# Attention phase of a four-layer kernel: two Newton steps replaced by a third-order and a second-order one, V scaled in three parts, two operations moved

## The diff under test

Four edits. GpSimd's three second-order steps (12 instructions) become one third-order step of 6 and one second-order step of 4, with one more buffer. V is scaled in parts of 4, 4 and 8 heads instead of 8 and 8; the first two are issued where the first half was, the third where the second half was, and TensorE waits for a part at quads 0, 1 and 2. The tanh of batch 0 moves ahead of the copies of K in its slot. The third output scaling by rows moves ahead of the second V sum.

```diff
--- before.py
+++ after.py
@@ -134,7 +134,7 @@
         osq = [sb(f"osq{i}", [P, PAIRS, T]) for i in range(2)]
         squares = sb("squares", [P, T])
         OUT, QK, VS = slice(0, 32), slice(32, 96), slice(96, 128)
-        z, zx, zy, za = (sb("z" + n, [P, 128]) for n in ("", "x", "y", "a"))
+        z, zx, zy, za, zw = (sb("z" + n, [P, 128]) for n in ("", "x", "y", "a", "w"))
         r_qk = [sb(f"r_qk{i}", [P, TPB, 2, HEADS]) for i in range(3)]
         r4 = [sb(f"r4{i}", [P, TPB, HEADS]) for i in range(3)]
         key_factor = [sb(f"key_factor{i}", [P, TPB, HEADS]) for i in range(2)]
@@ -177,6 +177,7 @@
         xr = x_res[:, :].rearrange("p (a d) -> p a d", a=TILES)
         LAST = BATCH - 1
         LATE = LAST - 2
+        V_PARTS = (0, 4), (4, 8), (8, HEADS)
 
         @block.sync
         def _(sp):
@@ -264,8 +265,8 @@
             def values(Q):
 
                 b, n = Q // QUADS, Q % QUADS
-                if n % 2 == 0:
-                    pe.wait_ge(v_scaled, 2 * b + n // 2 + 1)
+                if n < len(V_PARTS):
+                    pe.wait_ge(v_scaled, len(V_PARTS) * b + n + 1)
                 if Q:
                     pe.wait_ge(ob_ready, Q)
                 for half in range(2):
@@ -539,9 +540,9 @@
                     tanh(b - 1)
                 if far:
                     keep_qk(b + 2, 0, m0)
+                    if b == 1:
+                        tanh(0)
                     keep_qk(b + 2, 1, m2)
-                if b == 1:
-                    tanh(0)
 
             for s, (w, loaded, width) in enumerate(((w_q, w_q_loaded, DK), (w_kv, w_kv_loaded, DK + DV))):
                 act.wait_ge(loaded, 16)
@@ -624,13 +625,14 @@
                 at = VS.start + t * HEADS
                 v.reduce_sum(z[:, at:at + HEADS], sq_v[:, t, :].rearrange("p (h d) -> p h d", d=DV), AX.X).then_inc(vsum_ready, 1)
 
-            def scale_v(b, half):
-
-                if half == 0:
+            def scale_v(b, n):
+
+                if n == 0:
                     dve.wait_ge(key_factor_ready, b + 1)
-                own = slice(half * HEADS // 2, (half + 1) * HEADS // 2)
+                first, end = V_PARTS[n]
+                own = slice(first, end)
                 heads = v_raw[b % 2][:, :, :].rearrange("p t (h d) -> p t h d", d=DV)[:, :, own, :]
-                v.tensor_tensor(heads, heads, key_factor[b % 2][:, :, own].unsqueeze(3).to_broadcast([P, TPB, HEADS // 2, DV]),
+                v.tensor_tensor(heads, heads, key_factor[b % 2][:, :, own].unsqueeze(3).to_broadcast([P, TPB, end - first, DV]),
                                 ALU.mult).then_inc(v_scaled, 1)
 
             def square(Q):
@@ -672,7 +674,7 @@
                 nxt, far, old = b + 1 <= LAST, b + 2 <= LAST, b > 1
                 attend(4 * b)
                 if b:
-                    scale_v(b, 1)
+                    scale_v(b, 2)
                 if far:
                     normalize_x(b + 2)
                 late = old and b - 2 >= LATE
@@ -691,12 +693,13 @@
                 read_norms(b + 2, b - 1 if b else None, b + 1 if nxt else None, m1)
                 if late:
                     scale_ob(b - 2, 2, m2)
+                elif old:
+                    scale_ob_by_rows(b - 2, 2)
                 if nxt:
                     reduce_v(b + 1, 1)
                 if late:
                     scale_ob(b - 2, 3, m2)
                 elif old:
-                    scale_ob_by_rows(b - 2, 2)
                     scale_ob_by_rows(b - 2, 3)
                 attend(4 * b + 2)
                 if b == LAST:
@@ -706,6 +709,7 @@
                 attend(4 * b + 3)
                 if nxt:
                     scale_v(b + 1, 0)
+                    scale_v(b + 1, 1)
                 if late:
                     residual(b - 2, m1)
                 if 0 < b <= LATE:
@@ -759,8 +763,8 @@
             reduce_v(0, 1)
             first_factors()
             square(0)
-            scale_v(0, 0)
-            scale_v(0, 1)
+            for n in range(len(V_PARTS)):
+                scale_v(0, n)
             for b in range(BATCH):
                 slot(b)
             o, last = LAST - 1, LAST
@@ -823,13 +827,18 @@
                 if qk_of is not None:
                     pool.wait_ge(vsum_ready, 2 * qk_of + 2)
                 at = slice(0 if out_of is not None else QK.start, VS.stop if qk_of is not None else OUT.stop)
-                x, y, a = zx[:, at], zy[:, at], za[:, at]
+                x, y, a, w = zx[:, at], zy[:, at], za[:, at], zw[:, at]
                 link(g.tensor_scalar(x, z[:, at], NORM_FLOOR, None, ALU.max))
                 link(g.tensor_scalar(y.bitcast(I32), x.bitcast(I32), -0.5, RSQRT_MAGIC, ALU.mult, ALU.add))
-                for _ in range(3):
+                for cubic in (True, False):
                     link(g.tensor_tensor(a, y, y, ALU.mult))
                     link(g.tensor_tensor(a, a, x, ALU.mult))
-                    link(g.tensor_scalar(a, a, -0.5, 1.5, ALU.mult, ALU.add))
+                    if cubic:
+                        link(g.tensor_scalar(w, a, 0.375, -1.25, ALU.mult, ALU.add))
+                        link(g.tensor_tensor(a, a, w, ALU.mult))
+                        link(g.tensor_scalar(a, a, 1.875, None, ALU.add))
+                    else:
+                        link(g.tensor_scalar(a, a, -0.5, 1.5, ALU.mult, ALU.add))
                     link(g.tensor_tensor(y, y, a, ALU.mult))
                 if qk_of is not None:
                     r = r_qk[qk_of % 3]
```

## The computation

```python
x = x + _L0_attn_ref(_layernorm(x, axis=-1), L0_attn_Wq, L0_attn_Wkv, L0_attn_Wout)
...
def l2norm(t):
    n = jnp.linalg.norm(t, axis=-1, keepdims=True)
    return t / jnp.maximum(n, EPS)

def tanh_norm(t):
    n = jnp.linalg.norm(t, axis=-1, keepdims=True)
    return jnp.tanh(n) * (t / jnp.maximum(n, EPS))
...
q, k, v = (l2norm(q), l2norm(k), l2norm(v))
sim = jnp.einsum('bhid,bhjd->bhij', q, k)
attn = jnp.square(jax.nn.relu(sim))
out = jnp.einsum('bhij,bhjd->bhid', attn, v)
out = tanh_norm(out)
b, h, n, d = out.shape
out = out.transpose(0, 2, 1, 3).reshape(b, n, h * d)
return out @ Wout
```

## Where the time went without the edit

| | |
|---|---|
| time, median of 3 runs | 406.88 us (404.28 to 407.77) |
| profiled execution: its own time, its span | 403.66 us, 401.9 us |
| mean granted TensorE clock | 0.938 |
| busy: PE, DVE, ACT, POOL | 342.4, 283.1, 231.0, 175.5 us |
| chain that ended last, by engine | PE 57%, DVE 21%, ACT 11%, DMA 4%, issue 4%, POOL 2% |
| scaling V, L633 DVE | 16 instructions, 22.3 us, mean 1397 ns |
| summing the squares of V, L625 DVE | 16 instructions, 19.4 us, mean 1214 ns |

### Profiler output for the unedited kernel

How to read it: one execution, slowest core, us unless ns; L and a number is a source line. 1 busy time by engine, 2 the same in 40 slices (tenths; PEclk the granted TensorE clock), 3 DMA queues, 4 the chain that set the end, 5 groups by cost and what they waited for, 6 DMA issues and landing times.

```text
span 401.9 us, 6774 instructions
## 1 busy us (share of the span) xinstructions
PE 342.4 (85%) x2390; PEld 212.6 (53%) x2390; DVE 283.1 (70%) x669; ACT 231.0 (57%) x412; POOL 175.5 (44%) x318
## 2 busy tenths in 40 slices
PE   7689996999999999998789899797896588999910
PEld 3245554475665756556466665364643353788710
DVE  4897585868959687686967476989957965455524
ACT  2958786849668494873455436869736630344400
POOL 4002728265372735998452302400019104777750
PEclk9989999999999999999999999999978865999975
DMA  8500000502205050140000003900010002265337
GB/s 225 140 2 1 2 0 2 108 2 65 44 3 105 2 108 0 34 75 2 2 0 2 0 2 93 347 4 0 0 58 0 0 1 80 82 161 155 99 119 240
DMA packets 24100, 23.74 MB, mean 59 GB/s; under 512 B 3201, under 2 KB 20290, under 8 KB 23810
## 3 DMA queue, kind: packets, MB, share of 16 engines
q1 hardware_dynamic: 20994, 18.49, 17.6%
q0 software_dynamic: 1440, 2.97, 2.8%
q10 hardware_dynamic: 1632, 1.84, 1.3%
HBM read 17.70 MB, written 5.67 MB: 58 GB/s over the span
## 4 chain that ended last, share of the span: by engine, by line
PE 57%; DVE 21%; ACT 11%; DMA 4%; issue 4%; POOL 2%; POOLq 0%; ACTq 0%; DVEq 0%
PE at_av L276 8%; PE at_misc L225 7%; PE at_misc L303 7%; PE at_sim L259 6%; DVE at_attn L642 5%; PE mo_y L2090 4%; PE mo_h L2072 3%; PE at_misc L240 3%; ACT at_attn L489 3%; DVE at_v_raw L633 2%; DMA at_sel_f<-in_sel 2%; DVE at_ob L653 2%; PE at_misc L220 2%; DVE at_z L625 2%; PE mi_yf L1123 1%
## 5 line engine op out<-in xcount | busy, mean ns | idle before, releaser
L642 DVE TENSOR_TENSOR at_attn<-at_sim,at_attn 128x1024 f32<-128x1024 f32 x64 | 75.3, 1217 | 25.4 <-ACT at_attn L489 25.0
L489 ACT ACTIVATE at_attn<-at_sim 128x1024 f32<-128x1024 f32 x64 | 62.7, 1045 | 38.8 <-PE at_sim L259 38.8
L818 POOL TENSOR_TENSOR at_osq<-at_ob 128x512 f32<-128x512 f32 x32 | 38.1, 1201 | 62.3 <-ACT at_ob L497 62.2
L276 PE MATMUL at_av<-at_attn,at_v_raw 128*64 128x256 f32 x512 | 62.3, 386 | 0.7 <-DVE at_v_raw L633 0.7
L276 PEld LDWEIGHTS at_av<-at_attn,at_v_raw 128*64 128x64 f32 x512 | 33.9, 137 | 25.3 <-issue 7.8
L259 PE MATMUL at_sim<-at_q,at_k 32*128 32x256 f32 x512 | 39.1, 401 | 4.0 <-DVE at_attn L642 2.2
L2129 ACT ACTIVATE mo_hT<-mo_h,mo_b 128x320 f32<-128x320 f32 x32 | 16.2, 527 | 32.2 <-PE mo_h L2072 18.7
L259 PEld LDWEIGHTS at_sim<-at_q,at_k 32*128 32x128 f32 x512 | 24.4, 184 | 17.3 <-DVE at_attn L642 8.4
L225 PE MATMUL at_misc<-at_w_kv,at_xnT 128*128 128x512 f32 x64 | 32.1, 619 | 0.1
L303 PE MATMUL at_misc<-at_w_out,at_ob 128*128 128x128 f32 x256 | 30.4, 277 | 1.7 <-DVE at_ob L653 1.7
L303 PEld LDWEIGHTS at_misc<-at_w_out,at_ob 128*128 128x128 f32 x256 | 29.3, 192 | 3.9 <-issue 3.9
(11 more groups left out here) (315 smaller groups left out, 703.3 us busy)
## 6 DMA issues: line engine op xcount, KB each, us to landing
at_spread_f<-at_f_dram SPq DMA_DIRECT2D x10, 512.0 KB, 6.3
mo_w<-in_L_ffn_w SPq DMA_DIRECT2D x16, 256.0 KB, 3.8
mo_answers<-mo_zero SPq DMA_DIRECT2D x2, 1024.0 KB, 8.5
mo_got<-mo_answers SPq DMA_DIRECT2D x6, 256.0 KB, 4.2
mo_rows<-ro_rows SPq DMA_DIRECT2D x4, 276.0 KB, 2.6
at_w_kv<-in_L_attn_Wkv ACTq DMA_DIRECT2D x1, 640.0 KB, 4.7
x_res<-in_L_attn_tokens SPq DMA_DIRECT2D x2, 256.0 KB, 6.4
at_w_out<-in_L_attn_Wout SPq DMA_DIRECT2D x1, 512.0 KB, 9.4
```

What stands on the lines that cost most here:

```text
L276: last = mm(av[e * DV:(e + 1) * DV, half * T:(half + 1) * T], v_raw[b % 2][:, j, h * DV:(h + 1) * DV], attn[(2 * Q + half) % 4][:, e, j, : ...
L489: nc.scalar.activation(attn[n % 4][:, :, :, :].rearrange("p e j t -> p e (j t)"), sim[half][:, :, :], ACT.Relu).then_inc(relu_ready, 1)
L642: v.tensor_tensor(r, sim[half][:, :, :], r, ALU.mult).then_inc(attn_ready, 1)
L818: g.tensor_tensor(osq[b % 2][:, 2 * n:2 * n + 2, :], o, o, ALU.mult).then_inc(osq_ready, 1)
```

## Forecast, written ahead of the run

Attention batches were taken to follow a 24 us cycle of VectorE, ScalarE and TensorE handing over. Gains 2.1 + 0.5 + 1.1 = 3.7 us, less 0.2 for the extra instruction, gave 403.4 us from 406.9, range 400.6 to 406.0.

## Measured

Run time went up by 0.65%.

The changed kernel takes 408.41 us (median of 22 runs) against 406.73 us before (22 runs), 1.7 us more. All ratios in this text leave out the slow executions, those more than 1.5% above the fastest of the same kernel; here the ratio is 1.0065 with a 95% interval of 1.0035 to 1.0095, or 2.6 us, while the medians of the runs that are left (407.57 and 406.64 us) lie only 0.9 us apart. So the kernel is slower, by something between 0.9 and 2.6 us, where 3.5 us less were forecast, and 408.41 us lies outside the forecast range of 400.6 to 406.0 us. The profiled execution took 406.11 us, with a span of 404.3 us against 401.9.

The account below looks back on a forecast made before the run.

Parts of the forecast that it names:

- The third output scaling fills a 0.42 us hole: Middle attention batches: third scaling fills VectorE's idle time before the last two scalings, 0.42 us for five batches, 2.1 us.
- The split of V is worth 0.1 us a batch: First product with V starts after 4 heads, not 8; TensorE waits only 0.17 us there; about 0.5 us in all.
- GpSimd ready 1.0 us sooner and the tanh of batch 0 ahead of the keys: Batch 1: TensorE's 2.46 us wait for batch 0's factors shrinks by 0.9 to 1.3 us, say 1.1.
- The shorter norms: Inverse norms on GpSimd: two instructions fewer save about 1.0 us a batch, worth nothing in steady batches, where nothing waits.
- The way to the other side: Last third: clock dip lengthened by one 10 us slice at half speed, about 5 us, giving about 409; slower by over 1%: 0.07.

## Looking back

### Why the prediction was wrong

**The main cause.** V in three parts made the changed kernel slower: with V in halves again and everything else kept it took 402.76 us instead of 408.41, and no run of the one reaches a run of the other (401.18 to 404.35 against 404.84 and more). The first two parts now stand ahead of a small copy on VectorE that starts a long DMA path: rows of output factors go to DRAM and come back spread over the partitions. Two things met.

First, two half-size scalings are not two halves of the time. Beside GpSimd's squares of the attention output, the 8-head scaling took 1.68 us before; two 4-head ones take 2.59 us. With GpSimd writing ones in place of the squares they take 1.29 us. The rows fit two engines that take turns, instruction by instruction: before, one scaling stood against two squares, and it was GpSimd that paid (3.02 us for its pair, 2.48 after); now each of the two scalings waits for a square. By the Trainium skill ("SBUF — State Buffer", section "SBUF: two separate sides") a VectorE instruction with two SBUF inputs and a GpSimd instruction that reads SBUF share an exclusive lock: whichever starts first has it for the whole instruction, and "the other fully blocks". By that rule each further VectorE instruction beside a run of GpSimd instructions can cost one more wait, and this case's traces agree (2.59 against 1.29 us); that it is the reading, and not GpSimd's being busy at the same time, no run here separates, as the writes also take less time.

Second, the DMA path had almost no slack. From the start of the row copy to the first output scaling that uses the spread factors it took 128.67 - 119.39 = 9.28 us, and 9.34 to 9.44 us in the other three batches that waited. Before the change the copy started at 118.35 us, so the factors were there at about 127.6 us (an estimate from these rows), and VectorE came for them at 127.85: 0.2 us to spare, and in some batches less, as VectorE came 9.44 to 9.50 us after the copy. Counted from the start of the V scaling, the copy now starts 0.92 us later (2.52 us behind it instead of 1.60), and VectorE, which comes a little sooner than before, waits 0.92 us. No row of the trace before showed a wait there, because there was none.

The chain of the changed kernel shows the path that took over (start, duration, what):

```profile
116.95 2.51 DVE at_v_raw L635 x2
119.46 0.21 DVE at_f_rows L662
...
119.68 1.38 DMA at_f_dram<-at_f_rows
...
121.08 0.57 SPq L192
...
121.69 6.95 DMA at_spread_f<-at_f_dram
...
129.28 0.68 DVE at_ob L655
```

With V in halves again and everything else of the change kept, the kernel took 402.76 us against 407.55 for the kernel before in the same series, ratio 0.9904 (0.9863 to 0.9945). With V in three parts but the row copy moved ahead of the second part it took 399.88 us, ratio 0.9891 (0.9791 to 0.999). The split of V alone, on the kernel before, gave a ratio of 1.000 (0.9943 to 1.0056): its trace shows the same late spread, with waits of 1.04 to 1.09 us, but its times do not show a loss. From one output projection to the next, batches 3 to 5 and batch 6:

| kernel | batches 3 to 5, us each | batch 6, us | wait for the spread |
|---|---|---|---|
| before | 24.01 to 24.02 | 24.02 | none |
| the change | 24.09 to 24.26 | 25.58 | 4.0 us in 4 batches |
| the change, V in halves | 23.51 to 23.65 | 23.88 | 0.3 us in one |
| the change, row copy before the second V part | 23.27 | 23.76 | none |
| the change, GpSimd without the squares | 23.27 | 23.45 | 0.3 us in one |
| before, with V in three parts alone | 24.33 to 24.38 | 25.67 | 4.3 us in 4 batches |

**Step by step.**

- *The third output scaling fills a 0.42 us hole, once for each of five batches, 2.1 us.* The mechanism was right. The hole is gone in every batch, and with V in halves a middle batch is 24.02 - 23.58 = 0.44 us shorter. In the changed kernel it paid only in batch 2 (0.44 us), whose factor rows still came in time; in batches 3 to 6 the wait of 0.92 to 1.07 us on the spread ate it and more.
- *The split of V is worth 0.1 us a batch, 0.5 us in all, less a little for one more instruction.* This is the step that failed: the term was put at a gain of 0.3 to 0.5 us and turned out a loss. It looked only at who waits for the scaled V, TensorE, and not at what stands behind the scalings on VectorE. And the "little" for one more instruction, set at 0.2 us in all, was 2.59 - 1.68 = 0.91 us in four of the batches. With the row copy out of the way the split does gain: 23.58 - 23.27 = 0.31 us a batch, more than the 0.17 us that the forecast took for the most. Most of it is the earlier V: TensorE's first product with V starts 1.07 us after its scores instead of 1.32 us before the change. The matmul's own wait of 0.17 us was too small a measure: the load of its weights (the row at 118.47 us of the kernel before) had waited 0.57 us for V, and waits 0.33 us now.
- *GpSimd ready 1.0 us sooner and the tanh of batch 0 ahead of the keys are worth 1.1 us in batch 1.* The total was right: TensorE's wait fell by 1.17 us, from 2.46 to 1.29. One of its parts was a little smaller: from the first squaring of the guess to the end of the steps GpSimd took 5.04 us instead of 5.82, so it was ready 0.8 us sooner, not 1.0. Which of the two edits gave the rest was not tried apart.
- *The shorter norms (one third-order and one second-order step for three second-order ones) are worth nothing in the steady batches.* Nothing in the traces speaks against it: no scaling waits for its key factor.
- *The way to the other side is a longer stretch at low clock in the last third.* That was not it: from the last output projection to the end the changed kernel was 0.9 us faster. That the 409 us named for this case lies near the measured 408.41 is chance. The number also misses its own terms: the forecast of 403.4 us plus 5 is 408.4, and 5 us on top of an undone gain would have been about 412. The slower side came from the schedule, and a lower clock took part only behind the wait in batch 6, as below.

**What the late spread brought with it in batch 6.** There GpSimd also prepares weights of the next layer, and its squares come late. VectorE waited 0.99 us for the spread and then ran its two output scalings beside those squares:

```profile
176.77 2.49 POOL L822 TENSOR_TENSOR at_osq<-at_ob 128x512 f32<-128x512 f32 x2
...
177.14 2.66 DVE L655 TENSOR_TENSOR at_ob<-at_ob,at_spread_f 128x512 f32<-128x512 f32 x2 [0.99 <-DMA at_spread_f<-at_f_dram]
...
182.51 5.44 PE L304 MATMUL at_misc<-at_w_out,at_ob 128*128 128x128 f32 x32 [2.44 <-DVE at_ob L655]
```

Before the change the two scalings started ahead of the squares and took 1.28 us; now 2.66:

```profile
175.82 1.28 DVE L653 TENSOR_TENSOR at_ob<-at_ob,at_spread_f 128x512 f32<-128x512 f32 x2
...
176.56 2.44 POOL L818 TENSOR_TENSOR at_osq<-at_ob 128x512 f32<-128x512 f32 x2
...
180.49 3.81 PE L303 MATMUL at_misc<-at_w_out,at_ob 128*128 128x128 f32 x32 [0.64 <-DVE at_ob L653]
```

TensorE stood idle for 2.44 us instead of 0.64, and the projection behind it took 5.44 us instead of 3.81, at a granted clock of 0.69 (between its two levels of 1.2 and 2.4 GHz) in 182.5 to 188 us, where the kernel before was granted 1.00. So batch 6 alone lost 1.56 + 1.63 us.

**The sum.** Up to the end of that projection, batches 3 to 6 lost 0.42 + 1.56 + 1.63 = 3.6 us where 4 x 0.42 = 1.7 us of gain had been forecast: a difference of 5.3 us. The measured outcome lies 4.4 to 6.1 us from the forecast (3.5 us and a loss of 0.9 to 2.6). The two kernels that mend only the split have ratios of 0.9904 and 0.9891 against 1.0065, which is 1.6 to 1.7% or 6.5 to 7 us less. So the late spread and what followed from it are large enough for the whole miss. One thing does not fit: the split alone loses 4.3 us in its trace at the same places, but its ratio of 1.000 allows 2.3 us at most. Why its loss does not show in its times stays open.

The 1.65 us lost to a lower clock in 26.6 to 30.2 us of the profiled execution is no part of the miss as far as can be seen: the kernel with the row copy moved had the same stretch at 0.54 and a span of 398.3 us, and with V in halves the trace was 3.7 us behind the kernel before at about 60 us (the same V sum at 61.71 instead of 58.02), with a granted clock of 0.70 in that stretch. Whether an early V part has any share in it stays open.

### What to carry to other kernels

Before an instruction is split or another is put ahead of it, look at what is issued behind it on the same engine, and above all at whatever starts a long DMA path. A path that shows no wait can be 0.2 us or less from being the longest: take the time from the first instruction of the path to its landing, and compare it with when the consumer comes for it. Small work that starts a 9 us round trip through DRAM goes first. And beside GpSimd's squares the scaling of V, with both its inputs in SBUF, was cheaper whole (1.68 us) than in halves (2.59 us).

### What the runs showed of the hardware that was not expected

- Two 128x512 products with both inputs in SBUF took 2.59 us beside GpSimd squares and 1.29 us beside GpSimd writes; one 128x1024 product took 1.68 us beside the squares. One half-size product beside the squares took 1.15 or 1.32 us, so half the work cost well over half the time.
- A wait of TensorE of 2.44 us ahead of the output projection went with a drop of the granted clock behind it and 5.44 us instead of 3.81 for the same 32 matmuls; ahead of the same projection, waits of 0.87 us or less went with 3.7 to 3.8 us in every trace. With V in three parts on the kernel before it came again: a wait of 2.54 us, then 5.44 us, with a granted clock of 0.70 in 188.9 to 194.5 us. The clock was not tested by itself.
